# A decoder layer's cross-attention: the small transfers of the negated maxima, issued by ACT instead of SP

### What is the reference?

```python
q = (x @ Wq).reshape(b, n, N_HEADS, HEAD_DIM)
k, v = jnp.split(ctx @ Wkv, 2, axis=-1)
...
q = apply_axial_rope(q, pos_map)
k = apply_axial_rope(k, ctx_pos_map)
logits = jnp.einsum('bqhd,bkhd->bhqk', q, k) * scale
w = jax.nn.softmax(logits, axis=-1)
attn = jnp.einsum('bhqk,bkhd->bqhd', w, v)
...
return attn @ Wout + bout
```

### What does the change do?

ACT issues the four transfers of a quarter's maxima, at the end of the step in which it has copied them to `mT`; SP no longer waits for that copy and no longer issues them.

```diff
--- before.py
+++ after.py
@@ -757,19 +757,8 @@
                         sp.dma_start(as_f32(packed[row:row + n, 4 * f:4 * f + 4, :]), term[g, which, 0:n, at, c, :])\
                             .then_inc(chunk_in[f], 16)
 
-            def maxima(g, k):
-                sp.wait_ge(mt_done, g * 4 + (k + 1))
-                for c in range(2):
-                    for e in range(2):
-                        row = 64 * e + 48 + c
-                        sp.dma_start(as_f32(qT[row:row + 1, 4 * k:4 * k + 4, :]),
-                                     as_f32(mT[8 * c + e:8 * c + e + 7:2, k % 2, :])).then_inc(m_moved[k % 2], 16)
-
             def body(b, live):
                 for i in range(T):
-                    for k in range(4):
-                        for d in due(i, live, 4 * k + 5):
-                            maxima(b + d, k)
                     for d in due(i, live, -14):
                         if not (isinstance(b, int) and b + d + 1 >= B):
                             context(b + (d + 1))
@@ -1102,6 +1091,14 @@
                     act.wait_ge(m_moved[k % 2], g * 128 + k // 2 * 64)
                 nc.scalar.copy(mT[:, k % 2, :], av[0:32, S:2 * S]).then_inc(mt_done, 1)
 
+            def maxima_move(g, k):
+                act.wait_ge(mt_done, g * 4 + (k + 1))
+                for c in range(2):
+                    for e in range(2):
+                        row = 64 * e + 48 + c
+                        act.dma_start(as_f32(qT[row:row + 1, 4 * k:4 * k + 4, :]),
+                                      as_f32(mT[8 * c + e:8 * c + e + 7:2, k % 2, :])).then_inc(m_moved[k % 2], 16)
+
             def values_out(g, q):
                 act.wait_ge(av_done, g * 8 + (q + 3))
                 nc.scalar.copy(at[:, q % 2, :], av[:, 0:S]).then_inc(at_done, 1)
@@ -1142,6 +1139,9 @@
                             maxima_out(b + d, k)
                     for d, q in quads(i, live, LAGV):
                         values_out(b + d, q)
+                    for k in range(4):
+                        for d in due(i, live, 4 * k + 4):
+                            maxima_move(b + d, k)
 
             act.wait_ge(presets, 2)
             bodies(act, body)
```

### Where does the old version spend its time?

How to read it: one execution, slowest core, us unless ns; L and a number is a source line. 1 busy time by engine, 2 the same in 40 slices (tenths; PEclk the granted TensorE clock), 3 DMA queues, 4 the chain that set the end, 5 groups by cost and what they waited for, 6 DMA issues and landing times. The chain is left out here.

```text
span 1627.3 us, 24455 instructions
## 1 busy us (share of the span) xinstructions
PE 1380.9 (85%) x8442; PEld 1109.1 (68%) x8442; DVE 887.9 (55%) x1532; ACT 472.2 (29%) x731; POOL 504.4 (31%) x348
## 2 busy tenths in 40 slices
PE   5899999945478888888868569999999999999991
PEld 4677777735356566656645458888887879999990
DVE  5666666655556666766643666655556542222225
ACT  3222222223145455444544221111111113332220
POOL 1122222212533233322300230633315056456234
PEclk9999999977679899899988689999999999999996
DMA  6000000003333333333320950324000033345247
GB/s 278 1 1 0 0 0 0 1 1 124 93 109 112 99 93 112 106 99 100 107 67 2 365 207 20 110 85 146 20 20 33 13 130 136 136 139 184 79 125 250
DMA packets 86268, 150.41 MB, mean 92 GB/s; under 512 B 11696, under 2 KB 54832, under 8 KB 83888
## 3 DMA queue, kind: packets, MB, share of 16 engines
q1 hardware_dynamic: 79920, 114.77, 21.3%
q0 software_dynamic: 6272, 34.61, 6.0%
HBM read 88.25 MB, written 60.56 MB: 91 GB/s over the span
## 5 line engine op out<-in xcount | busy, mean ns | idle before, releaser
L972 DVE TENSOR_REDUCE b_mx<-b_rt 128x4 f32<-128x1024 f32 x128 | 156.5, 1223 | 144.1 <-PE b_rt L797 144.1
L1580 DVE SCALAR_TENSOR_TENSOR residual<-c_yp,c_shared,residual 128x512 f32<-128x512 f32 x176 | 127.4, 745 | 143.0 <-PE c_yp L43 142.9
L1114 ACT ACTIVATE b_pf<-b_rt,b_zero 128x1024 f32<-128x1024 f32 x128 | 142.8, 1116 | 215.3 <-PE b_rt L809 214.7
L797 PE MATMUL b_rt<-b_kT,b_qT 64*128 64x256 f32 x512 | 73.9, 371 | 95.6 <-DMA b_qT<-b_low 89.7
L41 PE MATMUL c_fc<-c_xh,c_w 128*128 128x512 f32 x352 | 137.1, 390 | 0.0
L43 PE MATMUL c_fc<-c_xh,c_w 128*128 128x512 f32 x352 | 137.0, 389 | 0.0
L42 PE MATMUL c_fc<-c_xl,c_w 128*128 128x512 f32 x352 | 137.0, 389 | 0.0
L797 PEld LDWEIGHTS b_rt<-b_kT,b_qT 64*128 64x128 f32 x512 | 44.7, 215 | 132.8 <-issue 63.0
L41 PE MATMUL c_fc<-c_ring,c_xTl 128*128 x312 | 105.2, 337 | 0.0
L43 PE MATMUL c_fc<-c_ring,c_xTh 128*128 x312 | 100.6, 322 | 0.0
L42 PE MATMUL c_fc<-c_ring,c_xTh 128*128 x312 | 100.2, 321 | 0.0
(11 more groups left out here) (288 smaller groups left out, 3510.0 us busy)
## 6 DMA issues: line engine op xcount, KB each, us to landing
c_eraw<-in_c_we POOLq DMA_DIRECT2D x8, 2176.0 KB, 9.7
c_xe<-c_rows_in SPq DMA_DIRECT2D x39, 256.0 KB, 3.1
c_rows_out<-c_ye SPq DMA_DIRECT2D x39, 256.0 KB, 2.1
c_rows_in<-c_xe SPq DMA_DIRECT2D x19, 512.0 KB, 10.2
c_rows_out<-c_xe SPq DMA_DIRECT2D x19, 512.0 KB, 10.1
c_wraw<-in_c_ws SPq DMA_DIRECT2D x11, 768.0 KB, 4.3
b_high<-b_hi SPq DMA_DIRECT2D x32, 256.0 KB, 2.3
b_low<-b_lo SPq DMA_DIRECT2D x32, 256.0 KB, 2.3
```

Of the source, the lines that this page charges most:

```text
L797: last = nc.tensor.matmul(rt[:, e, t * S:(t + 1) * S], qT[r, p, t * P:(t + 1) * P], kT[r, p, :], start=True, stop=True)
L972: nc.vector.tensor_reduce(out=mx[:, :, 2 * p:2 * p + 2].rearrange("p t e -> p e t"), in_=rt[:, 0:2, :].rearrange("p e (t s) -> p e t s", s ...
L1114: nc.scalar.activation(pf[:, s:s + 2, :], rt[:, 2:4, :], ACT.Exp, scale=XD ** -0.5, bias=zero[:, :]).then_inc(e_done, 1)
L1580: nc.vector.scalar_tensor_tensor(out=X[:, t, :], in0=yp[:, (n * 4 + k) % 3, :], scalar=shared[:, t:t + 1], in1=X[:, t, :], op0=ALU.mult, o ...
```

### How fast was the old version?

| | us |
|---|---|
| median of 3 runs | 1645.27 (1644.57 to 1647.97) |
| the profiled execution's own time | 1629.16 |
| its span | 1627.3 |
| TensorE (PE) busy | 1380.9 |
| VectorE (DVE) busy | 887.9 |
| ScalarE (ACT) busy | 472.2 |
| GpSimd (POOL) busy | 504.4 |

### What was predicted before the run?

TensorE was taken to carry cross-attention, stopping for late q and k quarters. 60 us gained less 15 us lost through ACT gives 45 us off 1645.27 us: 1600 us predicted, range 1570 to 1636 us.

### Faster or slower?

Faster: a run takes 3.2% less time than it did.

| | before | after |
|---|---|---|
| median, us | 1646.62 (4 runs, 1644.57 to 1651.03) | 1594.12 (4 runs, 1593.63 to 1596.88) |
| the profiled execution's own time, us | 1629.16 | 1593.63 |
| its span, us | 1627.3 | 1591.8 |
| first to last row product of cross-attention, us | 432.1 | 381.1 |

The ratio of after to before is 0.9681, with a 95% interval of 0.9657 to 0.9705: 52.5 us less. The spans differ by only 35.5 us, because the profiled execution of before was 17 us shorter than its median, and that is not in cross-attention: from the last row product to the end it took 764.3 us, the profile after 779.3 us and the six experiments 779 to 785 us. The stage itself became 51.0 us shorter, which is what the medians say.

What follows compares the result with a forecast made beforehand.

Steps and rivals of the forecast that it cites:

- The wait and the issues together are more than the lateness: Cross-attention, SP's order: without wait and issues, a quarter's transfers start up to 4.0 + 2.8 us earlier, against 2.8 us late.
- 60 us gained at the quarters: Cross-attention, TensorE before the row products of line 797: two thirds of 89.7 us waiting for quarters counted as gained.
- 15 us lost through ACT: Cross-attention: ACT's issues, 80 us, make exponentials about 0.8 us late, 26 us in all, 15 us of it reaching TensorE.
- the 45 us: Predicted net saving on the whole kernel: 60 us gained at the quarters less 15 us lost through ACT.
- The other side: Cross-attention: ACT becomes the limit, 32 moves hold TensorE 3.5 us each, 112 us lost, about 1667 us; chance of slower 0.08.

### Why the prediction held, and which of its terms were off

**The main cause.** The kernel became 52.5 us faster because nothing stands ahead of a quarter's twelve transfers in SP's program order any more. Before, SP waited there for ACT's copy of the maxima (129.3 us in 32 waits) and then spent 2.5 us on four small issues; the quarters landed late, and TensorE stood for them 89.7 us in 31 waits, 14.9 us of that before the very first quarter. With all transfers left on SP and the four small ones only moved behind the quarter, the kernel took 1589.3 us against 1647.3 us, so the order alone brings 58 us. ACT has no part in the gain, and neither has its separate queue: the small transfers went through SP's queue there.

**The wait and the issues together are more than the lateness: held.** The prediction set the wait (4.0 us) and the issues (2.8 us with the gap behind them) against a lateness of 2.8 us, so that taking away both was more than enough. It did not say what either would do alone. The runs show that they share one slack: with ACT issuing and only the wait put back on SP the kernel took 1604.9 us, with only four extra issues put back 1605.4 us, with both 1674.6 us, against 1594.1 us with neither. Apart they cost 11 us each, together 80 us.

**60 us gained at the quarters: held in size, wrong in place.** In the stage, the waits for a quarter fell from 74.8 us (89.7 less the 14.9 us of the very first) to 11.3 us, 63.5 us less. The size came out in part by luck: the prediction took two thirds of 89.7 us, where 14.9 us stand before the very first quarter and were not to be had, and of the other 74.8 us not two thirds went but 85%. The prediction kept back a third for the first quarter of a group, behind the stores of the rotated rows, and that is the wrong place. After the change the first quarter is late once more, in the second group (2.26 us at 476.86 us). In the second to the seventh group, one quarter each is late by 1.3 to 1.7 us, and it is the third: its second half stands in SP's order behind the first store of the next group's k. In the timeline after, the store of the low part goes out at 595.81 us, the last transfer of the quarter at 598.91 us, and TensorE starts at 601.29 us:

```profile
593.59 0.63 ACT L1086 CAST b_hi<-b_ac 128x512 fp32r<-128x512 f32 x1
...
594.30 1.28 POOL L1169 TENSOR_TENSOR b_lo<-b_ac,b_hi 128x512 fp32r<-128x512 f32 x1 [4.41 <-ACT b_hi L1086]
...
595.81 0.40 SPq L737 DMA_DIRECT2D b_low<-b_lo  x1
...
598.91 0.28 SPq L757 DMA_DIRECT2D b_qT<-b_low  x1
...
601.29 0.50 PE L786 MATMUL b_rt<-b_kT,b_qT 64*128 64x256 f32 x4 [1.45 <-DMA b_qT<-b_low]
```

POOL had waited 4.41 us for ACT's high copy, which itself came behind ACT's issues and the copies and the exponential that they held up. The last group has no group behind it whose k is stored, and none of its quarters is late. Nor is the third quarter of the first group, which has such a store ahead of it; so the store makes a quarter late only where little slack is left, and no run moved the store to show it.

**15 us lost through ACT: mis-sized, the waits that it caused come to 28.6 us.** The issues cost ACT what they cost SP (581 ns each against 573 ns), as assumed. But the prediction let them reach TensorE only through the exponentials and set that at 15 us, which is right for that way alone (16.3 us). They also delay the copy of x's high part, whose difference on DVE TensorE waits for (9.6 us), and there is one wait of 2.7 us of TensorE's own issue. The profile names no cause for that one, but a wait of 2.4 to 2.7 us stands at this place in all five kernels in which ACT issues four transfers per quarter, one of 5.0 us where it issues eight, and none where it issues none. Together they are 28.6 us. Measured by itself, with SP issuing behind the quarter in both kernels and four extra issues on ACT in one, the cost was 1610.4 - 1589.3 = 21 us by the medians and 13 us of the stage in the profiled executions: in that trace the waits that ACT's issues caused add up to 15.9 us, but the idle time rose by 9.1 us, because other waits became shorter. A further 4.4 us of idle time went to DVE's maximum, which TensorE reaches sooner.

**Left out: the clock, 21 us.** The sum counted idle time only. TensorE's idle time in the stage fell by 80.8 - 50.9 = 29.9 us (63.5 less 28.6, 4.4 and 0.6 us of small ones); its busy time fell by another 21.1 us for the same matmuls, because the mean granted clock of the stage rose from 0.88 to 0.96. So the 45 us came near the 51.0 us of the stage in part because two errors met: the loss through ACT was too small by 14 us, and the clock was missing with 21 us. The clock goes down as the idle time goes up over the runs, within 0.01: with 112.5 us idle (ACT issuing eight transfers a quarter) it was 0.85, with 96.4 us (wait and issues put back on SP) 0.87, with 80.8 us (before) 0.88, with 58.3 and 54.7 us (issues or wait alone put back) 0.95, with 56.0 us (four extra issues on ACT, SP issuing behind the quarter) 0.96, with 50.9 us (after) and 46.9 us (SP issuing behind the quarter) 0.96. The Trainium skill, "TensorE: Matmul & The Clock Gate", section "HAM oscillation — how this bites in real kernels", describes a kernel that waits for a transfer at every tile and is throttled anew each time. This case's trace agrees only in part. Before the change, the four matmuls of 256 columns right behind a wait for a quarter took 0.63 to 0.80 us after twelve of the 31 waits, and 0.50 or 0.51 us, as at the full clock, after the other nineteen; behind nine of these nineteen the clock fell within the next 3.3 us, behind ten it did not. The length of the wait alone does not decide it, as the last two of these rows show; behind the last one the clock stayed full:

```profile
593.19 0.79 PE L797 MATMUL b_rt<-b_kT,b_qT 64*128 64x256 f32 x4 [2.95 <-DMA b_qT<-b_low]
...
773.59 0.80 PE L797 MATMUL b_rt<-b_kT,b_qT 64*128 64x256 f32 x4 [1.95 <-DMA b_qT<-b_low]
...
788.63 0.50 PE L797 MATMUL b_rt<-b_kT,b_qT 64*128 64x256 f32 x4 [2.91 <-DMA b_qT<-b_low]
```

**The other side did not come, but it is near.** The prediction feared ACT as the limit, with TensorE held for 3.5 us at each of 32 moves, a figure for which it named no row. With four issues per quarter that is far off; with eight, 4.78 us at a time, the kernel took 1704.5 us, 110 us more than with four, or 3.4 us per quarter: 1.9 us of idle time and 1.3 us of the slower clock in the stage, and the rest outside it. Four issues hold ACT for 2.4 us, 77 us over 32 quarters. Of the first 77 us at most 28.6 us reached TensorE as waits, of the next 77 us 61.6 us as idle time.

### What carries over to other kernels?

A queue of issues is a program: before reading "waits for the DMA" as bandwidth, look at what stands ahead of that transfer on the engine that issues it, above all a wait for something that is needed later than the transfer behind it; moving it behind took no other engine's time and was worth as much here as giving it to another engine. Two delays ahead of one issue share its slack, so test them together as well as apart. And when idle time on TensorE goes away in many short pieces, count what the clock gives back: here 21 us on top of 30 us.

### What did the runs show of the hardware that was not expected?

An issue's cost does not go by bytes: on ACT 581 ns for 4 KB and 566 ns for 2 KB, on SP 573 ns for 4 KB and 285 to 375 ns (medians before) for a quarter's transfers of 64 and 72 KB; and ACT computes nothing meanwhile (2.71 us without work around four issues at 588.95 us of the profile after). On SP the four transfers of the maxima took 2.50 us and four of the same size from SBUF to DRAM 3.16 us.

The change put 1024 packets of 0.53 MB on a queue of its own (q10), but the kernel that kept them on SP's queue was no slower (1589.3 us). The Trainium skill, "DMA: Bandwidth & Descriptors", section "Issuing engines are not separate DMA queues", says that issuing from several engines saves only the time on the issuing sequencer; the runs agree. It calls that time usually small beside the transfer itself; here it was large enough to decide: eight issues per quarter on ACT instead of four cost 110 us, where the bytes are the same.

The slower clock amplified lost time by more than half: from four issues on ACT to eight, 61.6 us of added idle time in the stage brought 41.8 us of added busy time for the same matmuls.
